# One list of 74 expert blocks in place of two lists of 67

**Trace summary.** How to read it: one execution, slowest core, us unless ns; L and a number is a source line. 1 busy time by engine, 2 the same in 40 slices (tenths; PEclk the granted TensorE clock), 3 DMA queues, 4 the chain that set the end, 5 groups by cost and what they waited for, 6 DMA issues and landing times.

```text
span 1078.4 us, 22337 instructions
## 1 busy us (share of the span) xinstructions
PE 954.2 (88%) x6202; PEld 794.4 (74%) x6202; DVE 731.5 (68%) x3264; ACT 706.7 (66%) x1544; POOL 511.1 (47%) x646
## 2 busy tenths in 40 slices
PE   2799998979899998899998999998999799999980
PEld 1487544636777887788887987897888689889880
DVE  4978788689879787856977658975546534444455
ACT  3833335417868696968784878785776668767753
POOL 6262464573656554554375545567344521330230
PEclk9999998989999998999998999998999899999995
DMA  5800012002021101220112011202121320120107
GB/s 165 306 7 16 1 51 65 26 31 70 18 66 60 57 24 41 66 70 21 56 40 79 22 48 42 70 21 82 31 91 55 98 70 21 50 70 13 36 2 234
DMA packets 65539, 64.48 MB, mean 60 GB/s; under 512 B 14213, under 2 KB 49399, under 8 KB 64902
## 3 DMA queue, kind: packets, MB, share of 16 engines
q1 hardware_dynamic: 58446, 52.49, 16.1%
q0 software_dynamic: 6976, 10.57, 3.0%
HBM read 49.71 MB, written 17.86 MB: 63 GB/s over the span
## 4 chain that ended last, share of the span: by engine, by line
PE 53%; DVE 23%; ACT 8%; issue 7%; POOL 5%; another core or an unknown queue 2%; DMA 1%; ACTq 0%; DVEq 0%; POOLq 0%; SPq 0%
PE O L1189 17%; PE Z L1185 14%; DVE left L1847 5%; PE O L1212 4%; DVE top L1844 3%; DVE ring L2030 2%; PE HA L1201 2%; PE V L1201 2%; PE XB L1101 2%; ACT ring L1426 2%; ACT h L1445 1%; PE XB L1064 1%; PE XC L1064 1%; POOL sml L1497 1%
## 5 line engine op out<-in xcount | busy, mean ns | idle before, releaser
L1189 PEld LDWEIGHTS O<-kw,ring 128*128 128x128 f32 x2144 | 264.6, 195 | 29.6 <-issue 25.7
L1189 PE MATMUL O<-kw,ring 128*128 x2144 | 274.3, 280 | 13.6 <-issue 7.3
L1185 PE MATMUL Z<-kw,ring 128*128 x1072 | 258.7, 385 | 8.3 <-issue 6.2
L2030 DVE TENSOR_TENSOR ring<-ring 128x512 f32<-128x512 f32 (+1 forms) x239 | 167.2, 741 | 117.3 <-ACT ring L1426 110.8
L1185 PEld LDWEIGHTS Z<-kw,ring 128*128 128x128 f32 x1072 | 198.1, 193 | 41.0 <-issue 18.3
L1426 ACT ACTIVATE ring<-h,misc 128x512 f32<-128x512 f32 (+1 forms) x272 | 187.4, 712 | 31.2 <-PE Z L1185 12.3
L1431 ACT ACTIVATE ring<-ring 128x512 f32<-128x512 f32 (+1 forms) x169 | 103.9, 625 | 3.3 <-DVE rtab L2008 0.8
L1426 ACT ACTIVATE ring<-xa,misc 128x512 f32<-128x512 f32 (+1 forms) x136 | 95.3, 711 | 8.1 <-PE O L1189 4.0
L1635 POOL DMA_INDIRECT ybuf<-yk,places x67 | 67.9, 1014 | 59.8 <-DVE yk L2059 44.2
L1642 POOL DMA_INDIRECT ybuf<-ym,places x67 | 73.0, 1090 | 42.5 <-DVE ym L2067 23.4
L1614 POOL TENSOR_TENSOR zrs<-zrs,minus_half 128x4 f32<-128x4 f32 (+1 forms) x17 | 17.4, 1024 | 146.7 <-DVE zrs L2047 146.6
(11 more groups left out here) (373 smaller groups left out, 1716.9 us busy)
## 6 DMA issues: line engine op xcount, KB each, us to landing
mw<-in_L_ffn_mlp_W SPq DMA_DIRECT2D x71, 256.0 KB, 11.3
xkr<-rowbuf SPq DMA_DIRECT2D x67, 64.5 KB
xmr<-rowbuf SPq DMA_DIRECT2D x67, 64.5 KB
kw<-in_L_ffn_kan_sl_W SPq DMA_DIRECT2D x4, 1024.0 KB, 10.3
kw<-in_L_ffn_kan_sl_W SPq DMA_DIRECT2D x8, 512.0 KB, 15.1
xg<-in_x SPq DMA_DIRECT2D x8, 256.0 KB
xnew<-in_x SPq DMA_DIRECT2D x8, 256.0 KB
xkeep<-xnew POOLq DMA_DIRECT2D x8, 256.0 KB
```

The lines of the kernel that those rows point to most:

```text
L1185: t = pe.matmul(Z[b // 2][:, (b % 2) * F2:(b % 2 + 1) * F2], basis, kw0f[:, bass.ds(ek[s][b] + k * F2, F2)], start=(k == 0 and b % 2 == 0) ...
L1189: t = pe.matmul(O[:, b * D:(b + 1) * D], basis, kw1f[:, bass.ds(el[s][b] + k * D, D)], start=(k == 0 and b == 0), stop=(k == 2 * NG - 1), ...
L2030: tt(r, r, r, ALU.mult).then_inc(sq_vector, 1)
```

**Old kernel.**

| what | value |
|---|---|
| measured time, median of 3 (lowest, highest) | 1042.6 us (1040.65, 1043.92) |
| span of the profiled execution | 1078.4 us |
| TensorE busy (matmuls) | 954.2 us, 88% |
| VectorE busy | 731.5 us, 68% |
| ScalarE busy | 706.7 us, 66% |
| GpSimd busy | 511.1 us, 47% |
| share of TensorE in the chain that ended last | 53% (VectorE 23%, ScalarE 8%) |

**Reference program.**

```python
logits = x @ gate_W                                  # 8 experts, top 2, weights normalised
# experts 0 to 3
h = gelu(einsum('th,ehf->etf', x, mlp_W1) + b1)      # 128 -> 512
mlp_out = einsum('etf,efh->eth', h, mlp_W2) + b2     # 512 -> 128
# experts 4 to 7 (KAN)
h0 = layernorm(x) * g0 + b0
basis0 = 1 - tanh((h0 - grid) / 2)**2                # 8 grid points: 128 * 8 values
z = einsum('eti,eio->eto', basis0, kan_sl_W0)        # 1024 -> 256
h1 = layernorm(z) * g1 + b1
basis1 = 1 - tanh((h1 - grid) / 2)**2                # 256 * 8 values
kan_out = einsum('eti,eio->eto', basis1, kan_sl_W1)  # 2048 -> 128
```

**Modification.** The two lists become one of 74 blocks (19 steps) in which every block runs through the 8 + 16 parts of a KAN block. For an MLP block, tables made by the routing choose other addresses: five of the 24 parts take the MLP's own weights and the others a field of zeros. The GELU chunks are multiplied into five "own" buffers, in which VectorE takes, for every block by itself, either the square (KAN) or a product with a stand-in. The second half of the hidden layer is got out of layer 0's sums, so two separate products of the first MLP layer are left per step and none of the second. Loads, transposes, outputs and scatters of the MLP list go. The first chunk is 4 blocks of the one list (before: 4 of each). The ring grows to 16 buffers, in which other tiles find a place; the routing is longer; and the planned times of the groups are new.

```diff
-SLOTS = [2 * G * k - (4 if c == 0 else 0) + (7 if c == NCHUNK - 1 else 0) for c, k in enumerate(CHUNK_GROUPS)]
+EARLY = 3
+SLOTS = [1 + EARLY] + [2 * G] * (NCHUNK - 2)
+SLOTS += [2 * TOKENS // P + NX - 1 + EARLY - sum(SLOTS)]
...
-MIX = "0011011011011011011011" + "11"
+MIX = "0000" + "110" * 4 + "11111111"
...
+OWN0 = 0
+OWN1 = (4, 5, 6, 7)
...
-TURN = 7.7
+TURN = 3.1
...
-FIRST_USE = 150.0
+FIRST_USE = 145.7
...
-BEGIN = [35.3, 65.4, 113.5, 157.9, 164.9, 223.6, 283.2, 406.1]
-DUE = [92.3, 110.6, 165.8, 220.1, 363.9, 435.1, 505.0, 573.1]
+BEGIN = [28.2, 77.2, 98.5, 173.3, 192.6, 236.4, 291.4, 370.0]
+DUE = [98.5, 112.9, 152.5, 178.7, 286.0, 370.3, 451.1, 504.3]
...
             def use(c):
...
-                    basis = ring[:, c % RING, b * P:(b + 1) * P]
+                    basis = ring[:, SLOT[c], b * P:(b + 1) * P]
                     if layer == 0:
-                        t = pe.matmul(Z[b // 2][:, (b % 2) * F2:(b % 2 + 1) * F2], basis,
-                                      kw0f[:, bass.ds(ek[s][b] + k * F2, F2)],
+                        w = (a0 if own else b0)[s][b] + k * F2
+                        t = pe.matmul(Z[b // 2][:, (b % 2) * F2:(b % 2 + 1) * F2], basis, wall[:, bass.ds(w, F2)],
...
-            def mout(s, k):
...
             def square(c_):
                 dve.wait_ge(tanh_done, c_ + 1)
...
+                if is_own(c_):
...
+                    for b in range(BLOCKS_OF[s]):
+                        at = SLOT[c_] * GT + b * P
+                        t = tt(rf[:, at:at + P], rf[:, bass.ds(gs[s][b] + at, P)], rf[:, at:at + P], ALU.mult)
+                    t.then_inc(sq_vector, 1)
+                    return
...
+            def zhid(s, h):
+                act.wait_ge(h1_ps, 2 * s + h + 1)
+                gelu(s, 2 + h, (V, HA)[h], -1.0)
```

More of the change, by code:

```diff
@@ L67 @@
 TOKENS = NGROUPS * GT
-SLOTS = [2 * G * k - (4 if c == 0 else 0) + (7 if c == NCHUNK - 1 else 0) for c, k in enumerate(CHUNK_GROUPS)]
+EARLY = 3
+SLOTS = [1 + EARLY] + [2 * G] * (NCHUNK - 2)
+SLOTS += [2 * TOKENS // P + NX - 1 + EARLY - sum(SLOTS)]
+assert all(sum(SLOTS[:c + 1]) <= 2 * G * sum(CHUNK_GROUPS[:c + 1]) - (NX - 1) + EARLY for c in range(NCHUNK - 1))
 SUPERS = [(b + 3) // 4 for b in SLOTS]
@@ L80, with mix_slot @@
 MAXW = max(WIDTH)
-KCOLS = 6
+KCOLS = 12
+FLAT = 30.0
 RING = 8
-MIX = "0011011011011011011011" + "11"
-PARTS = []
+NHID = HC * NE
+MIX = "0000" + "110" * 4 + "11111111"
+PARTS, SLOT = [], []
 for _s in range(NSUPER + 1):
     _k = [0, 0]
-    for _layer in map(int, MIX):
+    for _i, _layer in enumerate(map(int, MIX)):
         if (_layer == 0 and _s < NSUPER) or (_layer == 1 and _s > 0):
             PARTS.append((_s - _layer, _layer, _k[_layer]))
+            SLOT.append(_i % RING)
         _k[_layer] += 1
 INDEX = {p: c for c, p in enumerate(PARTS)}
+BEFORE_IN_SLOT = [max([i for i in range(c) if SLOT[i] == SLOT[c]], default=None) for c in range(len(PARTS))]
+OWN0 = 0
+OWN1 = (4, 5, 6, 7)
+def mix_slot(layer, k):
+    return [i for i, ch in enumerate(MIX) if int(ch) == layer][k] % RING
+XA_SLOT = RING + mix_slot(0, OWN0)
+MG_SLOT = [RING + mix_slot(1, k) for k in OWN1]
+H1_SLOT = (RING + 1, RING + 4)
+Y_SLOT = RING + 7
+assert len({XA_SLOT, *MG_SLOT, *H1_SLOT, Y_SLOT}) == 8
+W_K0, W_K1, W_M2 = 0, NE * NG * F2, 2 * NE * NG * F2
+W_M1A = W_M2 + NE * HC * D
+W_ZERO = W_M1A + NE * F2
+N_ZERO = (NG - 1) * F2
+W_KC0 = W_ZERO + N_ZERO
+W_ALL = W_KC0 + NE * F2
+T_E, T_ROW, T_B0, T_A0, T_A1, T_B1, T_W1, T_K0, T_ST, T_N8 = range(10)
+NTAB = 10
+STAND_IN = RING * GT
+K1_AT = [OWN1.index(k) if k in OWN1 else k + len(OWN1) if k < OWN1[0] else k for k in range(2 * NG)]
+OWN_SCALE = 8
 DP = D + 1
@@ L208, in order @@
             res[e].append((start, key[1]))
-            if key[0] == "ACT/DVE":
+            if key[1][0] == "square":
                 squares[key[1][1]] = "scalar" if e == "ACT" else "vector"
@@ L217, in order, with is_own, squared @@
         return res, squares
+def is_own(c):
+    s, layer, k = PARTS[c]
+    return k == OWN0 if layer == 0 else k in OWN1
+def squared(c):
+    return ("DVE" if is_own(c) else "ACT/DVE", ("square", c))
 def experts(plan, start):
@@ L233, in experts @@
         f, at = BLOCKS_OF[s] / 4, times[i]
-        after = [("ACT/DVE", ("square", i))]
+        after = [squared(i)]
         if i > 0:
@@ L250, in experts @@
             after.append(("ACT", ("h1_turn", s, k // NG)))
-        part("ACT", ("tanh", i), 0.1 + 0.5 * f, at - 9.0, *after)
-        part("ACT/DVE", ("square", i), 0.1 + 0.46 * f, at - 6.0, ("ACT", ("tanh", i)),
-             *([("ACT/DVE", ("square", i - 1))] if i > 0 else []))
+        part("ACT", ("tanh", i), 0.1 + (1.0 if (layer, k) == (0, OWN0) else 0.5) * f, at - 9.0, *after)
+        after = [("ACT", ("tanh", i)), *([squared(i - 1)] if i > 0 else [])]
+        if is_own(i):
+            if layer == 0:
+                after.append(("DVE", ("regs", s)))
+            else:
+                j = OWN1.index(k)
+                after.append(("ACT", ("hid", s, j) if j < 2 else ("zhid", s, j - 2)))
+            part("DVE", ("square", i), 0.25 * BLOCKS_OF[s], at - 6.0, *after)
+        else:
+            part("ACT/DVE", ("square", i), 0.1 + 0.46 * f, at - 6.0, *after)
     for s in range(NSUPER):
@@ L263, in experts @@
         soon = began[s] - 20.0
[L264 to L267, removed]
+        part("SP", ("m_load", s), 1.2, soon, *routed, *([("PE", ("hid", s - 1, 1))] if s > 0 else []), ("PE", ("s4_spectrum",)))
+        part("PE", ("regs", s), 0.9, soon, *routed, *before, ("ACT", ("kan_const", 3, 0)), ("ACT", ("negate",)))
+        part("PE", ("regs_1", s), 0.8, last - 4.0, ("PE", ("use", INDEX[(s, 0, 4)])))
+        part("ACT", ("regs", s), 0.5, soon, *routed, *before, ("DVE", ("consts",)))
+        part("DVE", ("regs", s), 1.6, soon, *routed, *before, ("ACT", ("kan_const", 3, 0)))
         at = soon + 4.0
@@ L271, in experts @@
         after = [("SP", ("k_load", s), LANDED)]
[L272 to L276, removed]
+        if s >= 1:
+            after.append(("ACT", ("hid", s - 1, 1)))
+        else:
             after.append(("ACT", ("kan_const", 3, 1)))
@@ L284, in experts @@
[L284 to L301, removed]
@@ new lines, in experts @@
+             *([("ACT", ("tanh", INDEX[(s - 1, 0, NG - 1)])), ("PE", ("hid", s - 1, 1)), ("PE", ("use", INDEX[(s - 1, 0, OWN0)]))] if s > 0 else []))
+        for j in range(2):
+            at = times[INDEX[(s, 0, 4 + j)]]
+            part("PE", ("hid", s, j), 0.9 * f, at, ("ACT", ("k_in", s)), ("SP", ("m_load", s), LANDED), *([("PE", ("hid", s, 0))] if j else []),
+                 *([("ACT", ("zhid", s - 1, j)), ("ACT", ("h1_turn", s - 1, j))] if s > 0 else []))
+            part("ACT", ("hid", s, j), 0.28 * n, at, ("PE", ("hid", s, j)), *([("ACT", ("hid", s, 0))] if j else []),
+                 *([("PE", ("use", INDEX[(s - 1, 1, OWN1[j])]))] if s > 0 else []))
@@ L307, in experts @@
         for h in range(2):
[L308 to L313, removed]
+            part("PE", ("h1_turn", s, h), 0.45 * f, z + h, ("ACT", ("hid", s, h)), ("DVE", ("z_c", s)),
+                 *([("PE", ("h1_turn", s, 0)), *([("ACT", ("k_in", s + 1))] if s + 1 < NSUPER else [])] if h else []))
+            part("ACT", ("h1_turn", s, h), 0.35 * n, z + h, ("PE", ("h1_turn", s, h)))
+            part("ACT", ("zhid", s, h), 0.28 * n, z + 4.0 + 1.5 * h, ("ACT", ("h1_turn", s, h)), ("ACT", ("zhid", s, 0) if h else ("hid", s, 1)),
+                 *([("PE", ("use", INDEX[(s - 1, 1, OWN1[2 + h])]))] if s > 0 else []))
         over = ended[s + 1]
@@ L368, in attention @@
              *([(pe, ("s4_taps",))] if g == 0 else []))
-    part(dve, ("modulate", g), 1.78, at(0.61), (pool, ("ln1_again", g)), *[(act, ("film", g, b)) for b in range(G)], *old(pe, "xmlp_a", 3))
+    part(dve, ("modulate", g), 1.78, at(0.61), (pool, ("ln1_again", g)), *([(pe, ("kan_const", 3, 0, 3))] if g == 0 else []), *[(act, ("film", g, b)) for b in range(G)], *old(pe, "xmlp_a", 3))
     part(pool, ("modulate", g), 1.3, at(0.61), (dve, ("modulate", g)))
@@ L454, in setup @@
     part(act, ("s4_spectrum",), 0.4, 44.0, (pe, ("s4_spectrum",)))
+    part(act, ("negate",), 1.9, 70.0, (sp, ("late_loads", 6), 8.0), (act, ("s4_spectrum",)))
     part(pe, ("cols",), 0.9, 15.0, (sp, ("late_loads", 3), LANDED), (act, ("s4_turn",)))
@@ L613, in build @@
         jrow = sb("jrow", [1, MAXW])
[L614 to L626, removed]
@@ L627, in build @@
-        b2 = sb("b2", [P, NE, D])
-        mw1 = sb("mw1", [P, 4, HID])
+        rn = sb("rn", [P, 6, NX])
+        taken = sb("taken", [P, NX])
+        jbase = sb("jbase", [1, MAXW])
+        rge = sb("rge", [1, NX, MAXW])
+        rbase = sb("rbase", [1, MAXW])
+        rtab = [sb(f"rtab{c}", [1, NTAB, WIDTH[c]], I32) for c in range(NCHUNK)]
+        ring = sb("ring", [P, 2 * RING, GT])
+        kcols = sb("kcols", [P, NX, KCOLS])
+        kc1 = sb("kc1", [P, NX, D])
         xkr = sb("xkr", [P, 4, DP])
-        xmr = sb("xmr", [P, 4, DP])
```

(144 more changed lines are left out.)

279 lines of the change are left out of this document (134 added, 145 removed).

**Effect.** Faster: a run takes 3.0% less time than it did.

The changed kernel took 1011.7 us (median of 4 runs, 1006.8 to 1013.8) against 1043.1 us of the kernel before on the same chip: the ratio is 0.970, with a 95% interval of 0.967 to 0.973. That is 31.5 us less, where 52.6 us were forecast (1042.6 to 990), and it lies inside the forecast range of 966 to 1018 us.

What follows compares the result with a forecast made beforehand. TensorE was taken to bound the kernel from about 300 to 1000 us. From 1042.6 us, 43 us of TensorE work and 10 us of waits were to go, with a few microseconds back for VectorE and ScalarE: 990 us, range 966 to 1018.

Steps and rivals of the forecast that it cites:

- What bounds the kernel: From about 300 to 1000 us TensorE bounds it: busy 93 us of 100 with attention mixed in, 97 with experts only.
- The TensorE work taken out: In the expert steps, 16.75 steps of 37.0 us (620 us) become 18.5 of 31.2 us (577 us): 43 us less.
- The waits: Between a step's layers, about half of TensorE's 1.27 us waits for a square should go in 17 steps: another 10 us.
- VectorE's load: Bases for 74 blocks in place of 67, five parts squared block by block, take a few microseconds off the gain.
- The way to the other side: With attention mixed in, VectorE and ScalarE set the pace; steps stay at 39 us, two more come: about 1065 us; slower 0.06.

**Why the prediction was right in its direction and range, and too high in its gain.**

**What bounds the kernel: right at the end, half right where attention is mixed in.** The prediction said that TensorE sets the pace from 300 to 1000 us. With the two remaining MLP products of a step made four times over, which puts back 5.3 us of TensorE work per step, the changed kernel went from 1011.7 to 1085.0 us; 73 of 99 us showed. In the steps at the end all of it did (31.37 us became 36.74), in the eleven steps from the second to the twelfth 30 of 59 us; there about 17 us went into TensorE's waits and 12 us into shorter matmuls at a higher granted clock.

**The TensorE work taken out: right, and the main cause.** The kernel is 31.5 us faster because TensorE has about 43 us less of matmuls to do. The prediction summed 620 us of expert work before and 577 us after, 43 us less. In a second trace of the kernel before (1039.6 us) and the trace after, from the second step to the last product, the MLP's products fell from 122.6 to 30.9 us, the transposing steps from 28.8 to 27.3, and the two KAN layers rose from 466.8 to 516.8 us: -91.7 - 1.5 + 50.0 = -43.2 us. A step at the end went from 37.90 to 31.37 us. By the prediction's sums (37.0 and 31.2 us) 16.75 steps lose 97 us, and the list of 74 blocks instead of 67 takes more than half of that back: with one step of four blocks less the kernel took 978.7 us, 33.0 us less than with 74. The ring of 16 buffers in place of 8 and the new order of the parts within a step were not run by themselves; over all steps TensorE's waits did not fall, so the traces show no gain from them.

**The waits: wrong, and this is the step that failed.** The prediction read a wait of 1.27 us for a square in one step of the kernel before, took it for every step, and said that about half of it, 10 us over 17 steps, would go. That wait does not stand in every step. In the very trace it was read from it comes five times, 6.1 us in all (total us, times, longest):

```profile
PE O L1189 <- DVE ring L2030: 6.1, 5, 2.1
```

In the second trace it is 0.42 us in a step at the end, and 4.2 us in all. So the 10 us were never there. In the full steps at the end it did go, as foreseen. But over all steps TensorE's waits rose from 25.7 to 34.0 us. The waits of TensorE in these steps, the largest ones, before in the second trace:

```profile
PE O L1189 <- DVE ring L2030: 4.2, 6, 1.9
PE XA L1109 <- DVE scr L1836: 3.4, 2, 2.1
PE XB L1079 <- POOL film L1547: 3.3, 3, 1.5
PE XC L1086 <- DVE hh L1821: 3.1, 2, 2.5
```

and after:

```profile
PE O L1214 <- DVE ring L2088: 10.6, 5, 3.8
PE XB L1078 <- POOL attn L1563: 4.5, 1, 4.5
PE XA L1139 <- DVE hh L1847: 3.3, 4, 1.5
PE XC L1116 <- DVE hh L1847: 2.4, 2, 1.9
...
PE Z L1210 <- DVE ring L2088: 1.9, 2, 1.5
```

The largest is now on L2088, the five parts of a step that carry the MLP's work, which VectorE multiplies block by block: 12.5 us, where the squares cost 4.2 us before. So a term of -10 us became +8, which is 18 of the 21 us by which the gain was overrated; the rest of the difference lies in 8 us more of attention and filling products in the stretch, against which the tail gained 1 us and the timed runs 4 us more than the two traces differ by. These are single traces, and the timed runs of the changed kernel differ by 7 us among themselves.

**VectorE's load: right in kind, too small.** The prediction spoke of "a few microseconds" off the gain for it, but its 990 us are 1042.6 less 43 and 10 and hold no such deduction. With these five parts squared in one instruction for four blocks, which leaves out the MLP's product with the stand-in, and nothing else changed, the kernel took 1000.4 us: 11.2 us less, with TensorE's waits at 26.7 us. So the cost of this form alone is more than a few microseconds. The Trainium skill, in "VectorE: DVE Perf Modes", section "The TRN2 errata", says that VectorE pays a fixed cost for each instruction, so that many small tiles pay it many times. This trace agrees: a product of a quarter of the elements (128 against 512 per partition, one operand at an address from a register) keeps VectorE busy for 0.26 us (95.5 us for 370) against 0.67 us (96.8 us for 144), not a quarter of it.

**The way to the other side: it did not happen as a whole, but a relative of it would have.** The prediction's bad case was that VectorE and ScalarE, and not TensorE, set the pace in the steps with attention mixed in, at 1065 us. From 300 to 900 us TensorE is busy for 89.7 to 100.0 us of every 100 after the change; but in the mixed steps only 30 of 59 us of added products showed, and with 15 us less of VectorE's work those steps were 8 us shorter. So VectorE shares in setting the pace there; what part ScalarE has in it was not tested. What could have made it slower is the order: with the old planned times of the groups, the changed kernel took 1141.5 us, with 129.5 us of TensorE waiting, at places (35.2 us in two waits) for the next group's rows. That the shorter steps use up the rows sooner, so that each group is needed sooner, was not in the prediction; the change had moved the times with it. The new times are not the cause of the gain: in the kernel before, they alone made it 1066.1 us, 24 us slower.

**What to carry to other kernels.**

When two fixed lists are padded for the worst split, merging them can pay even if the cheaper kind of item is then worked in the dearer kind's shape; price both sides from one step's rows (here 5.8 us less of products in each of 16.75 steps, 97 us, against 1.75 more steps of 31.2 us, 55 us). A wait that is read from one step should not be multiplied by the number of steps before it has been counted over all of them (1.27 us times 17 would be 21.6 us, and the trace has 6.1 us of it), and it should be compared with a trace whose span is the timed one (0.42 us in a step here). After a change that speeds the consumer, the plan of what feeds it has to move with it: here the same instructions in the old order cost 130 us.

**What the runs showed of the hardware that was not expected.**

VectorE's products overlap in a row, so the mean duration of one overrates what a row of them costs. In the steps at the end of the changed kernel (start us, duration us, work):

```profile
862.80 3.74 DVE L2092 TENSOR_TENSOR ring<-ring 128x512 f32<-128x512 f32 x6 [3.82 <-ACT ring L1448]
866.57 2.73 DVE L2088 TENSOR_TENSOR ring<-ring 128x128 f32<-128x128 f32 x12
```

Twelve products of 128 elements with an address from a register take 0.23 us each here, and six of 512 elements 0.62 us each. Four of the small ones thus cost 1.5 times one large one; by the mean durations (4 x 322 against 716 ns) it would be 1.8 times, and an expected saving of 55 us of VectorE's time was 22 us.

The granted clock was lower where TensorE waited long. In the run of the changed kernel with the old planned times the mean granted clock of the expert stretch was 0.92, with more products on TensorE it was 1.00. In one of the two longest waits of the former, of 17.56 us, and after it (first the window of the wait's end, whose granted clock is the third number from the right):

```profile
905.00:915.30 10.30, 0.00 (x1) 0.00 (x1) 0.00 (x0) 0.00 (x0) 3.83 (x4) 0.50 0.40 109
919.08 1.92 PE L1225 MATMUL V<-ring,mw1b 128*128 128x128 f32 x8
```

The clock stood at 0.50, the lower of its two levels, and the eight matmuls after the wait took 1.92 us, which take 1.06 us in the trace of the change. TensorE's busy time in the expert stretch was 727.9 us against 696.7, but not all of that is the clock: the expert work itself took about 579 us against 575, attention 136 us against 117 for nearly the same matmuls (592 and 584), and 40 more filling products 9 us (worked out from the two traces). So a part of a wait can come back as longer matmuls, and busy times of two traces can be subtracted only with their clocks and counts beside them.
